# A graph network on one core: block tables in three loads, destinations four groups at a time, no float32 table rows

### What is the reference?

```python
h = relu(layernorm(x)); x = x + L0(h)   # two rounds: (h @ W0 + b0)[src] summed by dst, dense part, divided by its std
h = relu(layernorm(x)); x = x + L1(h)   # (h[src] @ W + b) summed by dst, divided by the degree
h = relu(layernorm(x)); x = x + L2(h)   # three convolutions: (h @ W)[src] * norm summed by dst
h = relu(layernorm(x))
e = concat([h[src], h[dst]]) ; e = relu(e @ Wm1 + bm1) @ Wm2 + bm2
e = e * edge_attr_96                    # 200000 x 96
m = segment_sum(e, dst)
x = x + relu(concat([h, m]) @ Wu1 + bu1) @ Wu2 + bu2
```

### What does the change do?

Three things. The pieces of a block's table come in three loads (pieces 0 and 1; 2 to 4; 5 and 6) where there were four (two, two, two and one); a load is issued once the last of its pieces has been used in the block before. In the edge network one transfer brings the destinations of four groups (4096 values to each of 128 partitions, into the space of `PARTS`) where each group had its own transfer of 1024 values. And the node work that runs inside the passes leaves out the stores of float32 rows to `table`, but for the last phase ("l2c"), whose rows the edge network reads; its semaphore is raised at once.

```diff
-LOADS = ((0, 2), (2, 2), (4, 2), (6, 1))
+LOADS = ((0, 2), (2, 3), (5, 2))
...
-        DROW = [work[:, 8840 + k * GE:8840 + (k + 1) * GE].bitcast(I32) for k in range(2)]
+        DROW = [PARTS[:, k * 8 * GE:(k + 1) * 8 * GE].bitcast(I32) for k in range(2)]
...
-            def destinations(g, row, k, reused=True):
+            def destinations(four, k, reused=True):
                 if reused:
-                    sp.wait_ge(e_oht, g - 1)
...
+                    sp.wait_ge(e_oht, four * 4 - 4)
+                n = E - four * 4 * GE if isinstance(four, int) and four == GROUPS // 4 - 1 else 4 * GE
+                sp.dma_start(DROW[k][:, 0:n], t["dst"][bass.ds(four * (4 * GE), n)].rearrange("(a e) -> a e", a=1
+                                                                                     ).to_broadcast([P, n])
+                             ).then_inc(e_dst[k], 16)
...
                 def eight(o):
                     for k in range(8):
                         g = o * 8 + (k + 4)
-                        destinations(g + 2, (g + 2) * GE, k)
+                        if k % 4 == 0:
+                            destinations(o * 2 + (k // 4 + 2), k // 4)
...
                 for g in range(2):
                     table_window(g, g, False)
-                    destinations(g, g * GE, g, False)
+                    destinations(g, g, False)
                 for g in range(4):
                     edge_loads(g, g * GE, g)
                     table_window(g + 2, (g + 2) % 4, g > 1)
-                    destinations(g + 2, (g + 2) * GE, g)
...
-            def store_rows(s, phase, half, u):
+            def store_rows(s, phase, half, u, inside=False):
...
-                act.dma_start(tables[phase % 2][:, bass.ds(t0 * D, n * D)], h[:, 0:n * D]).then_inc(s["tab"], 16)
+                if inside and PHASES[phase] != "l2c":
+                    act.sem_inc(s["tab"], 16)
+                else:
+                    act.dma_start(tables[phase % 2][:, bass.ds(t0 * D, n * D)], h[:, 0:n * D]).then_inc(s["tab"], 16)
...
-                def turned(g, k, pair):
-
-                    dve.wait_ge(e_dst[k], pair * 16 + 16)
+                def turned(g, o, n):
+
+                    k, four = n % 2, n // 4
+                    row = DROW[four % 2][:, n % 4 * GE:(n % 4 + 1) * GE]
+                    dve.wait_ge(e_dst[four % 2], o * 16 + (four // 2 + 1) * 16)
...
-                                      DROW[k].rearrange("w (p i) -> w i p", i=TPG),
+                                      row.rearrange("w (p i) -> w i p", i=TPG),
```

More of the change, by code:

```diff
@@ L660, in edge_network @@
                 for g in range(GROUPS - 8, GROUPS):
+                    if g == GROUPS - 8:
+                        destinations(GROUPS // 4 - 1, (GROUPS // 4 - 1) % 2)
                     if g + 2 < GROUPS:
-                        destinations(g + 2, min((g + 2) * GE, LAST), g % 4)
                         table_window(g + 2, (g + 2) % 4)
@@ L981, in last_x, with step @@
                     load_x(phase, 1, TURNS - 1)
-            def step(s, phase, q, half, u):
+            def step(s, phase, q, half, u, inside=False):
                 name = PHASES[phase]
@@ L997, in step @@
                 if name != "l2c" and q == (2 if name == "l0b" else 1):
-                    store_rows(s, phase, half, u)
+                    store_rows(s, phase, half, u, inside)
                     first_part(s, phase, half, u)
@@ L1114, in rows_and_first @@
             def rows_and_first(s, phase, half, u):
-                store_rows(s, phase, half, u)
+                store_rows(s, phase, half, u, True)
                 first_part(s, phase, half, u)
@@ L1138, in turn @@
                                 act.wait_ge(f_acc, i * SLOTS + (a * GG + UNIT_AT + 2))
-                            step(S, a + 1, q, half, i - 1)
+                            step(S, a + 1, q, half, i - 1, True)
                 turn(0, start=True)
@@ L1984, in turned @@
                     if isinstance(g, int) and g == GROUPS - 1:
-                        dve.tensor_tensor(OHT[k][:, 0:E - TAIL], DROW[k][:, 0:E - TAIL],
+                        dve.tensor_tensor(OHT[k][:, 0:E - TAIL], row[:, 0:E - TAIL],
                                           ESTART[:, g:g + 1].to_broadcast([P, E - TAIL]), ALU.is_equal
@@ L2007, in edge_network, with group @@
                 for k in range(2):
-                    turned(k, k, 0)
+                    turned(k, 0, k)
                     make(k, k, k + 1, e_sum, e_oh, places=EPLACES)
-                def group(g, k, pair):
-                    turned(g + 2, k % 2, pair + 1)
+                def group(g, o, k, pair):
+                    turned(g + 2, o, k + 2)
                     message(g, k % 2, pair)
@@ L2017, in eight @@
                     for k in range(8):
-                        group(o * 8 + k, k, o * 4 + k // 2)
+                        group(o * 8 + k, o, k, o * 4 + k // 2)
                         if unit and k == 6:
@@ L2025, in edge_network @@
                 for g in range(GROUPS // 8 * 8, GROUPS - 2):
-                    group(g, g, g // 2)
+                    group(g, 0, g, g // 2)
                 message(GROUPS - 2, 0, GROUPS // 2 - 1)
```

### What does the profiler show before the change?

The page is one execution under the profiler, slowest core; times in us unless marked ns, Lnnn a source line. Parts: engine busy times, 40 slices in busy tenths (PEclk is TensorE's granted clock), DMA queues, the critical chain, the costliest instruction groups (busy, mean ns, idle before and its releaser), DMA issues.

```text
span 7973.7 us, 148173 instructions
## 1 busy us (share of the span) xinstructions
PE 7034.0 (88%) x53210; PEld 5562.6 (70%) x53210; DVE 3585.7 (45%) x7241; ACT 1554.2 (19%) x3109; POOL 5626.4 (71%) x5798
## 2 busy tenths in 40 slices
PE   2999999899988999899988999899997888888887
PEld 1777777677767777677777777677775666666666
DVE  8888888243443333323222222233334444444444
ACT  4677777011110000000000000000001111111111
POOL 1766665577767777677767777677767777777776
PEclk9999999999999999999999999999998989989989
DMA  5333333666666666666666666666655555555554
GB/s 113 114 112 108 113 113 108 185 183 182 183 201 173 182 182 183 197 172 173 171 200 168 173 170 172 195 182 186 187 167 142 145 142 145 142 145 142 146 142 120
DMA packets 638139, 1268.10 MB, mean 159 GB/s; under 512 B 273268, under 2 KB 360247, under 8 KB 630791
## 3 DMA queue, kind: packets, MB, share of 16 engines
q1 hardware_dynamic: 357540, 779.04, 31.2%
q0 software_dynamic: 185344, 371.98, 19.8%
q10 hardware_dynamic: 94948, 113.19, 4.2%
HBM read 1076.55 MB, written 194.22 MB: 159 GB/s over the span
## 4 chain that ended last, share of the span: by engine, by line
POOL 55%; issue 18%; PE 9%; DVE 1%; DMA 1%; ACT 0%; ACTq 0%; DVEq 0%; POOLq 0%; SPq 0%
POOL GF L743 18%; POOL GF L754 18%; POOL work L754 18%; PE PS L2301 5%; PE PS L2420 1%; PE PS L2282 1%; PE PS L2357 0%; DMA GF<-newparts,SRC 0%; DMA newparts<-FREE 0%; PE PS L2167 0%; PE PS L2148 0%; PE PS L2379 0%; DMA xres<-work 0%; PE PS L2157 0%; DVE small L1444 0%
## 5 line engine op out<-in xcount | busy, mean ns | idle before, releaser
L2301 PE MATMUL PS<-PARTS,work 128*128 128x288 bf16 x26950 | 3505.9, 289 | 40.6 <-DMA PARTS<-newparts 30.0
L2301 PEld LDWEIGHTS PS<-PARTS,work 128*128 128x128 fp8e4 x26950 | 2656.5, 99 | 707.6 <-issue 43.1
L743 POOL DMA_INDIRECT GF<-table,SRC x2262 | 2251.4, 995 | 1008.7 <-issue 668.0
L754 POOL DMA_INDIRECT GF<-newparts,SRC x1760 | 1673.5, 951 | 708.5 <-issue 534.9
L754 POOL DMA_INDIRECT work<-newparts,SRC x1735 | 1670.5, 963 | 528.7 <-issue 528.7
L2420 PE MATMUL PS<-PARTS,work 128*128 128x289 bf16 x5390 | 962.4, 289 | 0.0
L1085 ACT ACTIVATE work<-PS 128x396 fp8e4<-128x396 f32 x1760 | 832.0, 500 | 338.5 <-PE PS L2357 300.4
L1799 DVE TENSOR_REDUCE FREE<-PS 128x96 f32<-128x288 f32 x440 | 201.0, 457 | 1543.8 <-PE PS L2282 1536.4
L2228 PE MATMUL PS<-work,QW 128*96 128x512 f32 (+1 forms) x782 | 500.7, 728 | 345.2 <-DMA GF<-table,SRC 318.3
L1726 DVE TENSOR_TENSOR work<-PS,REL 128x1024 bf16<-128x1024 f32 (+1 forms) x636 | 771.5, 1214 | 0.4 <-issue 0.4
L2357 PE MATMUL PS<-FREE 128*128 128x396 bf16 x1760 | 588.4, 336 | 97.3 <-DVE FREE L1719 59.2
(11 more groups left out here) (276 smaller groups left out, 5721.8 us busy)
## 6 DMA issues: line engine op xcount, KB each, us to landing
work<-amat SPq DMA_DIRECT2D x825, 448.0 KB
work<-in_dst_dram SPq DMA_DIRECT2D x195, 512.0 KB
amat<-work SPq DMA_DIRECT2D x55, 1568.0 KB
work<-in_edge_attr_dram SPq DMA_DIRECT2D x195, 384.0 KB
work<-amat SPq DMA_DIRECT2D x275, 224.0 KB
GF<-table,SRC POOLq DMA_INDIRECT x2262
PARTS<-newparts SPq DMA_DIRECT2D x35, 1008.0 KB, 8.2
GF<-newparts,SRC POOLq DMA_INDIRECT x1760
```

What stands on the lines that cost most here:

```text
L743: pool.indirect_dma_start(G[:, k, i, 0:D], None, table_rows[a % 2], bass.IndirectOffsetOnAxis(ap=SRC[:, tile:tile + 1], axis=0)).then_inc( ...
L754: pool.indirect_dma_start(GP[g % PLACE][:, i, :], None, part_rows[a % 2], bass.IndirectOffsetOnAxis(ap=SRC[:, tile:tile + 1], axis=0)).the ...
L2301: last = pe.matmul(PS[:, DENSE_B[b], 0:PQ], AB[m][:, jj * WIN:(jj + 1) * WIN].bitcast(FP8), PARTS[:, j * PQ:j * PQ + PQ], start=(j == 0), ...
```

### How long did it take before?

| | |
|---|---|
| time, median of 3 runs | 7970.5 us (7964.27 to 7976.93) |
| the profiled execution's own time | 7975.62 us |
| its span in the profile | 7973.7 us |
| TensorE matmul busy | 7034.0 us (88%) |
| GpSimd busy | 5626.4 us (71%) |
| VectorE busy | 3585.7 us (45%) |
| ScalarE busy | 1554.2 us (19%) |
| chain that ended last | GpSimd 55%, issue 18%, TensorE 9%, DMA 1%, VectorE 1% |
| mean granted TensorE clock | 0.96 of full speed |
| DMA traffic | 1268.10 MB, mean 159 GB/s |

### Did it help?

The edit hardly moved the run time (+0.19%).

The kernel takes 7989.56 us (median of 24 runs, 7976.37 to 8005.1) against 7975.02 us before (25 runs): the ratio is 1.0019, with a 95% interval of 1.0013 to 1.0025. It is some 15 us slower, and lies above the range of the prediction, which ended at 7977 us. It moves 24 MB less (1243.97 MB against 1268.10) with 12% fewer packets, and no engine has more to do by over 5 us.

What follows compares the result with a forecast made beforehand. GpSimd's gathers were taken to bound the passes and edge network. Loads and destinations were worth 0, the stores left out -8 us (4 at one pass end, about 1 at four others), giving 7963 us, between 7942 and 7977.

Steps and rivals of the forecast that it cites:

- the time of the five passes is GpSimd's: Five passes and edge network: GpSimd's 3495 gathers, 951 to 963 ns each, fill the time; no edit touches them, change 0.
- the 173.6 us of idle time: Ends of passes: GpSimd's only other idle time before its gathers, until the new node rows have been stored.
- the three loads are worth 0: Table products: their 40.6 us of idle time lie with PARTS and issue, so three loads hide as four did; 0.
- the transfers of destinations, four groups in one, are worth 0: Edge network: the destinations' transfer ends only 4.1 us of waits, before VectorE, which isn't the bound; 0.
- the stores left out give back 8 us at the ends of passes: Ends of passes: 4 us back where xres took 9.66 us to land, about 1 us at each of four others.
- The strongest way to the other side: Five passes: larger bursts land late, TensorE waits some 4 us a pass, 20 in all; slower by over 0.2%: 0.12.

### Why was the prediction wrong?

**That the time of the five passes is GpSimd's.** Its gathers do go at the same pace in both kernels, and only their own issue lies between them. But where pass five ends is another matter: GpSimd's last gather there starts at the same time as before (5950.0 us), and the first one of the next stage follows it 12.8 us later than before. The prediction counted the 173.6 us of idle time before the gathers of passes one to five; the gap behind pass five stands before the edge network's gathers and was not among them. Beside pass five, each turn of the node work is a ring of waits: TensorE's product for a unit, VectorE's copies, ScalarE's three stores, the landing of the third (the store of `xres`), ScalarE's next copy, TensorE's next product, for half 0 (five blocks of nodes) and then for half 1 (four). TensorE's part is the longest, since its table products stand between those of the node work: in the half turn shown here it has 30.7 us of the 42.7 us from one store to the next. The chain of waits runs through the ring store by store (one turn and the start of the next, of the kernel after):

```profile
5445.00 6.78 DMA xres<-work
...
5452.63 0.64 ACT work L866
...
5487.67 4.62 DMA xres<-work
...
5527.05 6.55 DMA xres<-work
```

GpSimd needs 80.7 us for the 64 gathers of a turn (880.2 us for 698 of them in the kernel before). In the kernel after the ring took 82.0 us (from the store at 5281.91 to that at 5773.81, six turns), with 6.9 and 5.2 us on average in its two landings. With the 4.3 and 5.3 us of the kernel before in the same turns it would need, by this estimate, about 79.6 us, less than GpSimd. So GpSimd set the pace of a turn before with only about 1.1 us to spare, and after the change the ring runs 1.3 us a turn behind it. Over the ten turns that carry node work that is 13 us. Measured, the gap at the end of pass five grew by 12.8 us (39.66 to 52.45, from gather to gather). That the two numbers agree so well is partly luck: the lag, read from the stores of half 0 against the pass's first gather, was under 1 us in the first four turns, 3.0 in the fifth, 9.3 in the ninth and 13.1 in the tenth. The same estimate gives 79.3 us for the kernel with its loads cut as pieces 0-2, 3-4 and 5-6 (6.0 and 3.3 us in the landings), under GpSimd's pace, and that kernel lost nothing (ratio 0.9993).

**That the three loads are worth 0, since no table product waits for a table.** This is the step that failed. The observation stands: the products don't wait for tables after the change either. But from it I concluded that the loads can be moved freely, and looked only at who waits for the loads, not at what else is in flight when they are issued. The main cause of the measured +15 us is that in pass five the 672 KB load is issued 0.18 us ahead of a 240 KB store on another queue, whose landing ScalarE waits for; the store then takes 7.0 us in place of 4.3, and the pass ends 12.8 us later. Shown: the three loads alone gave 7991.08 us, ratio 1.0028 (1.0016 to 1.0039); with four loads put back in the changed kernel it took 7967.21 us, ratio 0.9994; with the three loads kept but that store issued ahead of its two neighbours it took 7974.29 us, ratio 1.0002, and the gap at the end of pass five was 39.0 us as before. So this store accounts for some 13 to 15 us of what the loads cost; the rest is under "What stays open". The Trainium skill, "DMA: Bandwidth & Descriptors", section "Issuing engines are not separate DMA queues", says that transfers started by different engines run on the same 16 DMA engines and interleave. The traces agree: ScalarE's store took 7.0 us with SyncE's load 0.18 us ahead of it, and 4.3 us with the nearest loads 2.0 us ahead and 1.5 us behind.

**That the transfers of destinations, four groups in one, are worth 0.** Nothing measured speaks against it, though they were not run alone: VectorE waits 7.5 us for them instead of 4.1, the edge network's gathers take 1950.1 us against 1949.9, and with four loads the rest of the change, destinations and stores together, gave a ratio of 0.9994 (0.9985 to 1.0003).

**That the stores left out give back 8 us at the ends of passes.** Not seen. The float32 store was issued just ahead of an `xres` store that took 9.66 us to land at the end of pass two, and I had counted on 4 us there. GpSimd's gap from gather to gather at that place is 26.7 us before, 26.8 after, and 26.7 in the changed kernel with four loads put back. In the last of these the `xres` store took 7.84 us in place of 9.66, so even this landing gave back 1.8 us rather than 4, and none of it came through: the store was issued 1.0 us later behind the last gather, and the load of x behind it took 3.92 us in place of 2.77. The gaps at the ends of the five passes sum to 146.0 us before and 147.3 with four loads. The step that failed was to take the bytes ahead of a store for the time ahead of it. The 5.6 us by which the median with four loads lies under the kernel before are within the interval of its ratio.

**The strongest way to the other side.** The prediction named larger bursts that land late and make TensorE wait, 4 us in each of five passes, 20 us in all and about 7983 us, and gave all outcomes slower by over 0.2% a chance of 0.12. The larger load was the cause, but by another path (a store's landing, not tables or gathers), and with 12.8 us in one pass; that the sizes are alike is luck. The range up to 7977 us left too little room for it: the trace before showed ScalarE waiting for this landing in nearly every unit of pass five, and I did not work out how near that ring was to GpSimd's pace.

**What stays open.** The loads cut as pieces 0-1, 2-4 and 5-6 cost something besides this store. With the store moved ahead the kernel is still 7.1 us slower than with four loads, and the kernel with the other cut (7968.88 us) isn't. In the profiled executions the gaps at the ends of passes one to four sum to 106.3 us before and 108.4 with four loads, but 116.4 after, 115.7 with the three loads alone, 115.5 with the store ahead, and 112.8 with the other cut. What lengthens them was not tried. The largest part is at the end of pass one, where the granted TensorE clock was 0.86 of full speed before (2310 to 2360 us) and 0.67 to 0.75 in all the others (means over stretches at the 1.2 and the 2.4 GHz level), the kernel with four loads among them, so that the clock alone doesn't tell them apart. The stretch from the last gather's start to the end is 34.2 us before and with four loads, but 39.1 after, 37.4 with the three loads alone, and 39.0 and 39.2 with the store ahead and with the other cut. In it TensorE waits before the last dense products for nothing that the profile shows, 2.7 us before and 5.7 after; the tables aren't loaded in this stage. One execution of each was profiled. Why a load close ahead makes the store land later, and how much is due to its place and how much to its size, isn't shown either.

### What carries over to other kernels?

Before transfers are merged or moved, look not only at who waits for them but at every transfer with a waiter that is issued within a microsecond or two of their new place, on any queue. Where an engine seems to bound a stage, work out the period of the next ring of waits as well; here it lay, by estimate, 1.1 us of 80.7 under the bound, and a landing some 2.5 us later cost 13 us in one pass. On a queue with several stores, try first the one whose landing is waited for: here that took the ratio from 1.0019 to 1.0002.

### What did the runs show of the hardware?

- A 240 KB store on ScalarE's queue, behind two others of 240 KB, let the wait behind it end 4.3 us after its issue with the nearest loads 2.0 us ahead of it and 1.5 us behind, 6.1 us with a 448 KB load issued 0.17 us ahead by SyncE (and a 672 KB load 4.7 us ahead), and 7.0 us with a 672 KB load issued 0.18 us ahead. Ahead of the two other stores, and with the 672 KB load 0.8 us behind it, it took 2.2 us.
- 12% fewer packets and 24 MB less traffic didn't speed up GpSimd's gathers: they took 5594.0 us busy against 5595.4.
